# Softmax attention: score products in four PSUM banks, transposed probabilities in one, and one transpose of x in the expert-mixed attention

### What does this kernel compute?

```python
# L0a (L1a adds a bias by relative position and masks keys; no scale)
q = split(x_ln @ W_q + b_q); k = split(ctx @ W_k + b_k); v = split(ctx @ W_v + b_v)
scores = q @ k.T / sqrt(8);  scores = where(mask == 0, NEG, scores)
x = x + (softmax(scores) @ v) @ W_o + b_o
# L3f
weights = zeros((B, 4)).at[top2].set(softmax(top2_logits))      # per sequence
def moe_proj(W, b):
    Wc = einsum('be,ecd->bcd', weights, W)
    return einsum('btc,bcd->btd', x_ln, Wc) + (weights @ b)[:, None, :]
x = x + (softmax(q @ k.T / sqrt(8)) @ v) @ Wo + bo
```

### Which lines change?

The scores get four PSUM banks, one for each head group, of which the first 256 columns are used; all eight score products of a tile are issued in one round, and the semaphore between the two rounds is gone. The transposed probabilities get one bank in place of two, so that the second half of the transposes waits until ScalarE has read the first. The transposed output and the output projection go to the bank of the value product, and the output projection and the addition to x move from lag 8 to lag 7. The normalization of x moves from VectorE to ScalarE, the mask's conversion from VectorE to GpSimd. In L3f the normalized x is transposed once, and VectorE multiplies the transposed tile by the four expert weights as it leaves PSUM. The weights are read for that in one DMA, the same values to all partitions.

```diff
-        psS = pb("S", [P, 1024])
-        psPT = pb("PT", [P, 1024])
+        psS = pb("S", [P, 4, 512])
+        psPT = pb("PT", [P, 512])
         psT = pb("T", [P, 512])
         psQKV = pb("QKV", [P, 512])
         psO = pb("O", [P, 512])
-        psOY = pb("OY", [P, 512])
+        ON, Y = 256, 384
...
+                if masked:
+                    for u, s in at(i, r, 2):
+                        wait(pool, mask_loaded[s], turns(u, s, 32 if key_mask else 16))
+                        wait(pool, s_done, u - 3)
+                if out_bias is not None:
+                    for u, s in at(i, r, 1):
+                        wait(pool, xhat_made, u + 1)
...
+                if masked:
+                    for u, s in at(i, r, 2):
+                        pool.tensor_scalar(Mb[:, s], M_raw[:, s], 0.0, MASKED, ALU.is_equal, ALU.mult
+                                           ).then_inc(mask_made, 1)
...
+            def transposed(u, s, half):
+                for gj in range(4):
+                    h = 8 * half + 2 * gj
+                    mm = pe.transpose(psPT[:, P * gj:P * gj + P],
+                                      less[:, s % 2, h:h + 2, :].rearrange("p h k -> p (h k)"), c.ident[:, :])
...
                     wait(pe, less_made, u)
                     if masked:
                         wait(pe, mask_made, u + 1)
-                        for hb in range(2):
-                            pe.matmul(psS[:, 512 * hb:512 * hb + 512], c.ident_bf[:, :],
-                                      Mb[:, s, :].unsqueeze(1).broadcast_to([P, 8, S]),
+                        for g in range(4):
+                            pe.matmul(psS[:, g, 0:256], c.ident_bf[:, :],
+                                      Mb[:, s, :].unsqueeze(1).broadcast_to([P, 4, S]),
                                       start=True, stop=True, skip_group_check=True)
                     if rel is not None:
-                        for hb in range(2):
-                            pe.matmul(psS[:, 512 * hb:512 * hb + 512], rel["flip"][:, :],
-                                      rel["parts"][:, 8 * hb:8 * hb + 8, :].rearrange("p h k -> p (h k)"),
+                        for g in range(4):
+                            pe.matmul(psS[:, g, 0:256], rel["flip"][:, :],
+                                      rel["parts"][:, 4 * g:4 * g + 4, :].rearrange("p h k -> p (h k)"),
                                       start=False, stop=True, skip_group_check=True)
-                    for g in (0, 2):
-                        scores(u, s, g, not masked).then_inc(s_rows, 1)
+                    for g in range(4):
+                        for b in range(B2):
+                            mm = pe.matmul(psS[S * b:S * b + S, g, 0:256],
+                                           still[32 * g:32 * g + 32, s, S * b:S * b + S],
+                                           wide[32 * g:32 * g + 32, s, b].rearrange("p j n -> p (j n)"),
+                                           start=not masked, stop=True, skip_group_check=True)
+                    mm.then_inc(s_done, 1)
+                for u, s in at(i, r, 1):
+                    wait(pe, xhat_made, u + 1)
+                    wait(pe, xT_kept, u)
+                    pe.transpose(psT[:, 0:P], xhat[:, s, :], c.ident[:, :]).then_inc(xT_done, 1)
+                for u, s in at(i, r, 7):
+                    wait(pe, on_made, u + 1)
+                    wait(pe, x_summed, u)
+                    pe.transpose(psO[:, ON:ON + P], On[:, s, :], c.ident[:, :]).then_inc(oT_done, 1)
+                for u, s in at(i, r, 5):
+                    wait(pe, less_made, u + 1)
+                    wait(pe, pt1_kept, u)
+                    transposed(u, s, 0).then_inc(pt0_done, 1)
+                for u, s in at(i, r, 7):
+                    wait(pe, oT_kept, u + 1)
+                    pe.matmul(psO[:, Y:Y + P], oT[:, s, :], w["o"][:, :], start=True, stop=True,
+                              skip_group_check=True).then_inc(y_done, 1)
                 for u, s in at(i, r, 4):
                     wait(pe, qk_kept, u + 2, NT)
                     wait(pe, v_kept, u)
...
-                    wait(pe, s_rows, 2 * u + 2)
-                    for g in (1, 3):
-                        mm = scores(u, s, g, False)
-                    mm.then_inc(s_done, 1)
-                for u, s in at(i, r, 1):
-                    wait(pe, xhat_made, u + 1)
-                    wait(pe, xT_kept, u)
-                    for e in range(NE):
-                        mm = pe.transpose(psT[:, P * e:P * e + P], xhat[:, s, e, :], c.ident[:, :])
-                    mm.then_inc(xT_done, 1)
...
                 for u, s in at(i, r, 5):
-                    wait(pe, less_made, u + 1)
-                    for half, (kept, done) in enumerate(((pt0_kept, pt0_done), (pt1_kept, pt1_done))):
-                        wait(pe, kept, u)
-                        for gj in range(4 * half, 4 * half + 4):
-                            mm = pe.transpose(psPT[:, P * gj:P * gj + P],
-                                              less[:, s % 2, 2 * gj:2 * gj + 2, :].rearrange("p h k -> p (h k)"),
-                                              c.ident[:, :])
-                        mm.then_inc(done, 1)
+                    wait(pe, pt0_kept, u + 1)
+                    transposed(u, s, 1).then_inc(pt1_done, 1)
...
-                for u, s in at(i, r, 8):
-                    wait(pe, oT_kept, u + 2, NT)
+                for u, s in at(i, r, 6):
                     wait(pe, x_summed, u)
-                    pe.matmul(psOY[:, P:2 * P], oT[:, s, :], w["o"][:, :], start=True, stop=True
-                              ).then_inc(y_done, 1)
-                for u, s in at(i, r, 6):
-                    wait(pe, on_made, u)
                     wait(pe, v_kept, u + 1)
-                    wait(pe, pt0_kept, u + 1)
                     wait(pe, pt1_kept, u + 1)
...
+                for u, s in at(i, r, 7):
+                    wait(act, oT_done, u + 1)
+                    wait(act, y_done, u - 3)
+                    if moe:
+                        for b in range(B2):
+                            last = act.activation(oT[:, s, S * b:S * b + S], psO[:, ON + S * b:ON + S * b + S],
+                                                  ACT.Identity, bias=moe["v_bias"][:, bass.ds(B2 * u + b, 1)])
+                        last.then_inc(oT_kept, 1)
...
+                for u, s in at(i, r, 5):
+                    wait(act, o_done, u - 1)
+                    wait(act, pt0_done, u + 1)
+                    act.activation(PT[:, s % 2, 0:4, :].rearrange("p g n -> p (g n)"), psPT[:, :], ACT.Exp
+                                   ).then_inc(pt0_kept, 1)
+                if not moe:
+                    for u, s in at(i, r, 1):
+                        wait(act, xT_done, u + 1)
+                        wait(act, qk_done, u - 3)
+                        act.activation(xT[:, s, 0, :], psT[:, 0:P], ACT.Copy).then_inc(xT_kept, 1)
...
                 for u, s in at(i, r, 5):
-                    wait(act, o_done, u - 1)
-                    for half, (kept, done) in enumerate(((pt0_kept, pt0_done), (pt1_kept, pt1_done))):
-                        wait(act, done, u + 1)
-                        act.activation(PT[:, s % 2, 4 * half:4 * half + 4, :].rearrange("p g n -> p (g n)"),
-                                       psPT[:, 512 * half:512 * half + 512], ACT.Exp).then_inc(kept, 1)
+                    wait(act, pt1_done, u + 1)
+                    act.activation(PT[:, s % 2, 4:8, :].rearrange("p g n -> p (g n)"), psPT[:, :], ACT.Exp
+                                   ).then_inc(pt1_kept, 1)
...
+                for u, s in at(i, r, 0):
+                    wait(act, xT_done, u - 3)
+                    act.activation(xhat[:, s, :], c.x[:, u, :], ACT.Identity, bias=c.nmr[:, bass.ds(u, 1)],
+                                   scale=c.rstd[:, bass.ds(u, 1)]).then_inc(xhat_made, 1)
...
-                    S3 = psS[:, :].rearrange("p (h k) -> p h k", k=S)
-                    dve.tensor_reduce(mx[:, s, :], S3, AX.X, ALU.max).then_inc(max_made, 1)
-                    wait(dve, max_made, u + 1)
-                    wait(dve, pt1_done, u - 1)
-                    dve.tensor_tensor(less[:, s % 2], S3, mx[:, s, :].unsqueeze(2).broadcast_to([P, H, S]),
-                                      ALU.subtract).then_inc(less_made, 1)
-                for u, s in at(i, r, 0):
-                    wait(dve, xT_done, u - 3)
-                    if moe:
-                        dve.tensor_scalar(moe["xn"][:, s, :], c.x[:, u, :], c.rstd[:, bass.ds(u, 1)],
-                                          c.nmr[:, bass.ds(u, 1)], ALU.mult, ALU.add).then_inc(xn_made, 1)
-                        wait(dve, xn_made, u + 1)
-                        for e in range(NE):
-                            last = dve.tensor_scalar(xhat[:, s, e, :], moe["xn"][:, s, :],
```

(140 more changed lines are left out.)

### What did one profiled run look like?

The page is one execution under the profiler, slowest core; times in us unless marked ns, Lnnn a source line. Parts: engine busy times, 40 slices in busy tenths (PEclk is TensorE's granted clock), DMA queues, the critical chain, the costliest instruction groups (busy, mean ns, idle before and its releaser), DMA issues. The chain is left out here.

```text
span 2979.9 us, 87755 instructions
## 1 busy us (share of the span) xinstructions
PE 2324.1 (78%) x30352; PEld 1680.3 (56%) x30352; DVE 1920.1 (64%) x4494; ACT 1343.9 (45%) x3582; POOL 971.6 (33%) x1144
## 2 busy tenths in 40 slices
PE   3999947879999599998888532978831944999996
PEld 2666624556666477765555321756620524888885
DVE  5888736978888598983444441755533775666664
ACT  2555426744444344443443421546621770555553
POOL 2322203631111255554554036025563041222221
PEclk9999968999999799999999765999965555999998
DMA  4000000000000100000000201014421310000002
GB/s 105 22 21 20 13 8 1 0 13 15 14 14 12 25 1 0 0 0 25 21 21 19 78 21 43 0 61 121 120 58 47 91 31 2 3 0 0 0 0 58
DMA packets 162956, 82.12 MB, mean 28 GB/s; under 512 B 59099, under 2 KB 157335, under 8 KB 162839
## 3 DMA queue, kind: packets, MB, share of 16 engines
q1 hardware_dynamic: 145630, 54.27, 7.0%
q0 software_dynamic: 7456, 21.91, 2.4%
q10 hardware_dynamic: 9752, 4.42, 0.6%
HBM read 60.60 MB, written 19.93 MB: 27 GB/s over the span
## 5 line engine op out<-in xcount | busy, mean ns | idle before, releaser
L1247 POOL TENSOR_TENSOR L1f_hl<-L1f_h,L1f_hh 128x512 fp32r<-128x512 f32 x128 | 176.6, 1390 | 198.3 <-DVE L1f_hh L1259 190.2
L1224 ACT ACTIVATE L1f_h<-L1f_H,L1f_w_b 128x512 f32<-128x512 f32 x192 | 132.5, 690 | 149.6 <-PE L1f_H L792 131.4
L343 POOL TENSOR_TENSOR L3f_wide<-L3f_flat,head_of_row 128x512 f32<-128x512 f32 x64 | 66.6, 1041 | 321.7 <-ACT L3f_flat L506 321.7
L343 POOL TENSOR_TENSOR L1a_wide<-L1a_flat,head_of_row 128x512 f32<-128x512 f32 x64 | 66.6, 1041 | 272.3 <-ACT L1a_flat L514 272.3
L523 DVE TENSOR_REDUCE L3f_mx<-L3f_S 128x16 f32<-128x1024 f32 x64 | 78.4, 1225 | 113.6 <-PE L3f_S L359 113.6
L1259 DVE CAST L1f_hh<-L1f_h 128x512 fp32r<-128x512 f32 x192 | 126.4, 672 | 30.8 <-ACT L1f_h L1224 23.9
L343 POOL TENSOR_TENSOR L0a_wide<-L0a_flat,head_of_row 128x512 f32<-128x512 f32 x64 | 68.5, 1070 | 214.9 <-ACT L0a_flat L511 214.9
L743 DVE BATCH_NORM_STATS2 ln_stats<-x_all (+1 forms) x64 | 18.8, 294 | 166.1 <-PE L2a_S L642 166.0
L1761 PE MATMUL L3a_X<-ident,L3a_xhat 128*128 128x128 f32 x64 | 30.5, 476 | 108.3 <-DVE L3a_xhat L1806 108.3
L1492 POOL TENSOR_TENSOR L2f_routed_hl<-L2f_routed_h,L2f_routed_hh 128x512 fp32r<-128x512 f32 x66 | 85.1, 1289 | 90.0 <-ACT L2f_routed_hh L1583 81.1
L626 POOL TENSOR_TENSOR L2a_wide<-L2a_flat,head_of_row 128x512 f32<-128x512 f32 x64 | 66.6, 1041 | 141.9 <-PE L2a_psX L696 89.5
(11 more groups left out here) (470 smaller groups left out, 7783.3 us busy)
## 6 DMA issues: line engine op xcount, KB each, us to landing
sorted_x<-L2f_gate_zero SPq DMA_DIRECT2D x22, 256.0 KB, 3.7
L2f_routed_xhat<-sorted_x SPq DMA_DIRECT2D x22, 256.0 KB, 2.8
sorted_y<-L2f_routed_y_out SPq DMA_DIRECT2D x22, 256.0 KB, 2.4
x_all<-x SPq DMA_DIRECT2D x8, 512.0 KB, 11.2
L0a_ctxT<-ctx_T SPq DMA_DIRECT2D x64, 64.0 KB, 1.9
L1a_ctxT<-ctx_T SPq DMA_DIRECT2D x64, 64.0 KB, 1.9
L2a_ctxT<-ctx_T SPq DMA_DIRECT2D x64, 64.0 KB, 1.9
L3a_ctxT<-ctx_T SPq DMA_DIRECT2D x64, 64.0 KB, 1.9
```

The costliest lines, as they stand in the source:

```text
L343: pool.tensor_tensor(wide[:, s], flat[:, s, :].rearrange("p (b n) -> p b n", b=B2).unsqueeze(2).broadcast_to([P, B2, 4, S]), c.head_of_row ...
L1224: act.activation(h[:, q % 3, :], psH[:, q % 2, :], ACT.Relu, bias=b1[:, q:q + 1]).then_inc(h_kept, 1)
L1247: pool.tensor_tensor(hl[:, q % 3, :], h[:, q % 3, :], hh[:, q % 3, :], ALU.subtract).then_inc(hl_pool, 1)
```

### What were the times without the change?

| what | value |
|---|---|
| median time of three runs | 2987.81 us |
| the profiled execution | 2982.01 us, span 2979.9 us |
| TensorE busy | 2324.1 us (78%) |
| VectorE busy | 1920.1 us (64%) |
| ScalarE busy | 1343.9 us (45%) |
| GpSimd busy | 971.6 us (33%) |
| scores of L0a, first to last weight load | 48.6 to 359.6 us |
| scores of L1a, first to last weight load | 631.2 to 970.5 us |
| scores of L3f, first to last weight load | 2536.8 to 2949.7 us |
| max and subtraction of one tile's scores, VectorE | 1.22 us each |
| granted TensorE clock, 75 to 298 us (inside L0a) | 1.00 |

### What did the forecast say?

Bound: TensorE's fixed order of work, closely followed by the single-score-buffer loop. 64 steps times 0.60 us in each of L0a and L1a, 0.97 in L3f: 138 us off 2988, perhaps a few more from one DMA; predicted 2848 us, range 2805 to 2900.

### Faster or slower?

The edit cost 2.8% of the run time.

The changed kernel takes 3071.46 us, the median of 8 runs (3069.66 to 3073.61), against 2987.4 us for the kernel before, the median of 8 runs beside it: a ratio of 1.0282, 95% interval 1.027 to 1.0293, slower by 84 us. The profiled execution has a span of 3070.2 us against 2979.9. All engines but ScalarE and GpSimd are less busy than before (VectorE 1758.2 us, from 1920.1).

A forecast was written before the change was run, and what follows sets the result against it.

The forecast's parts named there:

- the few microseconds forecast: Expert weights: broadcasting them in one DMA may give a few microseconds besides the 138 us.
- TensorE's step falls by 0.60 us in each stage: L0a, L1a, L3f: one of two score rounds goes, saving TensorE 0.60 us a step if four head groups run together.
- the score loop: Loop through the single score buffer (scores, maximum, subtraction, scores again): loses 0.98 us, gains some 0.28, so falls by 0.70.
- The waits it named: TensorE: second half of the transposes for the first's exponential, output projection for a same-step copy; they take something back.
- the slow case: All three stages: the two new waits stop TensorE some 0.8 us a step, giving 3004 us; chance of slower 0.07.
- 0.97 us a step faster: L3f: 0.60 us from the score round and 0.37 from four transposes (0.49 us) becoming one (about 0.12).
- off the path: Moved additions and moved normalization add nothing to the step; normalization and mask conversion cost ScalarE some 0.35 us a step.

### Why was the prediction wrong?

- **What it said.** It forecast 2848 us in place of 2988, by taking 0.60 us a step off all three attentions for the removed score round and 0.37 more off L3f for three transposes fewer. The kernel took 3071.46 us, 84 us more than before.
- **The main cause.** The new order of TensorE's step made it wait for other engines within the step. The value projection (0.38 us in L0a; the prediction calls it the value product) moved from between the two score rounds to behind the output projection. The q and k projection writes the same PSUM bank, and so waits until ScalarE has copied the value projection: in L0a it starts 1.01 us after the second half of the transposes, of which a half takes 0.44 us in the kernel before (0.87 for both). With the value projection and its copies early again, and nothing else changed, the kernel took 2987.55 us on a chip where the kernel before took 2982.55: 1.0019 of it, where the change had 1.0282.
- **Size of the removed work: right.** Eight score products in four banks take 0.61 us to the next group of TensorE, the four of one round in two banks took 0.60. In L0a the 0.6 us were there and were spent on waits: by the starts, 0.57 us for the value copies (1.01 less 0.44) and 0.26 us for the copy of the transposed output (0.70 less 0.44). The four transposes of x in L3f, 0.49 us, became one of 0.12 to 0.14 us, as estimated. And the expert weights landed 4.1 us after the issue of their one DMA, where the slower of two had taken 11.9 us: the few microseconds forecast are of that size.
- **"TensorE's step falls by 0.60 us in each stage": the step that failed.** It held the rest of the step fixed: it saw the value projection leave the score loop and charged nothing for where it went. In one step of L0a before, 1.88 us of TensorE's step stood between the value projection and the q and k projection (second score round 0.59, transposes of x and output 0.42, transposes of the scores 0.87), and 1.32 us between the transposed output and the output projection (0.87 and 0.45). After the change half the transposes of the scores, 0.44 us, is all that stands in either place. In L0a the step went from 4.92 to 5.20 us.
- **The waits it named were not the ones.** It reckoned with the second half of the transposes waiting for the exponential of the first, and with the output projection waiting for a copy of the same step. The first hardly came; the second did, and the wait for the value copies, not named, was the larger in L0a. Its price for the slow case, 0.8 us of waits a step, fits L0a and L1a (0.60 saved and yet 0.28 and 0.21 lost), but by luck, as the waits are others; it does not fit L3f.
- **L3f: the largest error.** Forecast as 0.97 us a step faster, it became 1.02 slower. TensorE's next transpose of x waits for VectorE's product with the expert weights, and this stood behind the reciprocal, which waits for the last work of TensorE's step. So a loop closes: value product, reciprocal, product, transpose, copy, output projection, value projection, its copies, q and k, value product again, 7.78 us in the chain of waits, with VectorE and ScalarE in it. With only the product moved ahead of the reciprocal, the step of L3f fell from 7.55 to 7.00 us and the kernel to 3033.05 us; with the value projection early alone, which also covers this wait, to 6.57.
- **The banks are not to blame, the order is.** With all banks, buffers and operations of the change, and each wait given some work of TensorE in front of it, the kernel took 2903.09 us, 0.9728 of the kernel before. That is about 80 us faster, not 138: in a step of L0a the groups other than the scores take 0.22 us more than before, 0.16 of it the transposes of the scores in two halves, and L3f gained 0.50 us a step of the 0.97. Whether the rest can be had back was not tried.
- **Relief of an engine that is not the limit.** VectorE lost 162 us of work in all, and the kernel got slower. ScalarE paid 0.49 to 0.51 us a step for the normalization, not 0.35, and the prediction had it off the path: with the product in L3f ahead of the reciprocal, TensorE's transpose of x waited 17.0 us in all for it, in 42 steps. Nor did TensorE run quite without a gap before: in L0a it waited some 0.44 us in one step of four for VectorE's conversion of the mask. After the conversion had moved to GpSimd, a gap of 0.43 us stood at the same place.
- **Banks as locks.** The Trainium skill, "PSUM — Partial Sum Buffer", section "PSUM bank collisions raise a hardware error", says to guard PSUM by bank, or more finely by bank and quadrant of the partitions, and not by address, since two engines on one bank in the same partitions collide. The kernel's semaphores guard whole banks: q and k are written to other columns than the value projection, and yet wait for its two copies (0.58 us in L0a). No run here broke the rule to see what comes.

### What carries over to other kernels?

When an engine runs its work in a fixed order and is nearly full, price a change of order like a change of work: for each group, ask who must read its bank or buffer, how long that takes, and what stands between it and the next writer. Sharing a bank is free only when enough other work lies between its users; put the group whose result another engine must carry away early, and its dependent late. A loop through several engines (here a product behind a reciprocal behind the last matmul of the step) is found by following one buffer around, before any busy share is looked at.

### What was not expected of the hardware?

- Sixteen score records on four row groups and two column groups take the same 0.61 us as eight on two row groups (0.60): nothing was lost by running twice as many side by side. The Trainium skill, "TensorEngine Tiling (Array Packing)", section "Gotcha 1: PSUM Pressure", says that different row tiles write to different banks and cannot access the same one at the same time. The changed kernel, with one bank for each of the four row groups, agrees with that; no run here had two row groups write one bank side by side.
- Normalizing a tile of 128x128 takes ScalarE 489 to 506 ns on the mean. On VectorE it had taken 370 ns in L0a but 1057 ns in L1a, where it mostly began within 0.1 us of GpSimd's product of 1.04 us. A single one there took 0.34 us clear of the product, 0.89 us when it began 0.23 us into it, 1.06 us at 0.06 and 1.14 us when both began together; each of the three ended 0.08 us after the product. The Trainium skill, "SBUF — State Buffer", section "SBUF: two separate sides", tells of a port pair that VectorE, in some of its modes, and GpSimd take in turn, for a whole instruction. The trace agrees, by the common end. What the move by itself was worth is not shown: no run moved the normalization alone.
